# A decoder layer on eight cores: a new order of the first loads, the first norm's inputs and the slot queries moved into the last quad, weights stored as slabs

## The chip, the cores and the metric

The kernel runs on the 8 cores of one Trainium2 chip. Each core computes one of the eight batch elements (512 tokens of 512 channels) and shares no data with the others. The metric is the device time in microseconds of the slowest core. A core has five engines that run beside each other and meet at semaphores: TensorE (PE), VectorE (DVE), ScalarE (ACT), GpSimd (POOL) and SyncE (SP). Here SP issues the loads and stores, and ScalarE's queue issues the reads that bring the bands back (below). Each engine works through its own list strictly in order; a wait at the head of a list holds all that stands behind it.

## What is computed

All in float32:

```
x  = layernorm(x + attn(x))            # 16 heads of 32
x  = layernorm(x + xattn(x, ctx))      # 16 heads of 64, causal mask
x  = layernorm(x + ffn(x))

attn:   scores = (q.k + q.E[l-r] + k.E[l-r]) / sqrt(32)     # E: 1023 distances, 32 wide
        h = softmax(scores) v @ Wo + bo + x;  layernorm(h) * gamma + beta
xattn:  softmax(mask(q k / 8)) v @ Wo + bo                  # q from x, k and v from ctx
ffn:    o = slots + mha(slots, x, x)                        # 16 slots, d_W*, 16 heads of 32
        for each of the 16 experts, on its own slot row:
            h = layernorm(o_e) * g + b
            o_e += (silu(h W1 + b1) * silu(h Wg + bg)) W2 + b2     # 512 -> 2048 -> 512
        mha(x, o, o)                                        # c_W*
```

## The kernel before

The program runs five phases one behind the other; at the end of each, all engines meet at a barrier. `keep` is a buffer of four tiles of 1 MB that outlives the phases, `kept(keep, i)` is its tile i.

**self_attention.** The 16 heads are worked in four quads of four heads. A quad has 16 ticks: tick i is head i // 4 of the quad and tile of 128 query rows i % 4. The loop over g runs from -2 to 4; g = -2 and -1 are the opening, in which the work ahead of quad 0 is done, and g = 4 is the drain. At tick i of quad g:
- TensorE computes a score (`score`, L220 and L222: q.k plus the position term of k), the transposition of an earlier tile of probabilities (`turn`, L233), and `bands`, the position terms q.E and k.E, for the tile that lies LEAD = 13 ticks ahead (L248, L252). Between these it projects q and k of the quad after the next one (Q_AT, K_AT; L272), v of the next (V_AT), and, spread over the ticks by the table KV_AT, k and v of the later cross-attention from the context (`project_kv`, L320).
- A band has 640 columns for 512 keys and must be sheared, each row shifted by one: ScalarE copies it out of PSUM (`stage`, L389), SP writes it to DRAM (`write`, L160), and ScalarE's queue reads it back with a skewed address (`read_k`, `read_q`, L418). The lead of these reads is RK_LEAD, RQ_LEAD = 6, 5 ticks.
- VectorE adds the position term and finds the maximum (L535), ScalarE takes the exponential (`softexp`, L378), VectorE the reciprocal (L542), GpSimd multiplies the tile by it (`norm`, L619), TensorE transposes it, VectorE copies it out (`pt_out`, L552). `cx_out` (L562) adds the context sum of a half quad into `ctx1`.
- TensorE and VectorE need both operands of q and k split in a high and a low part ("hi", "lo"), stacked in `a_qs` and `a_ks`; for quad 0 VectorE stacks both, for later quads GpSimd the high ones.
- `project_rows` multiplies finished quads of `ctx1` with Wo, for the first norm, at the ticks of ROWS_AT counted from the end of the last quad (0 is the first tick of the drain). ROWS_DONE = 2 of the four quads are done there.

**first_norm.** SP loads x by tile, the transposed slot queries, d_Wq (1 MB), d_WkT (1 MB), eight pieces of the cross-attention's b_wq, and more. TensorE finishes the row projections (`project`), computes the slot queries (`queries`, L721) and multiplies d_WkT into them (`folded`). GpSimd adds bo and beta to x (`add_bo`, L781; `add_beta`). VectorE sums (L801), takes statistics, normalises (L821), takes statistics again. TensorE transposes the rows and makes the first queries of the cross-attention.

**cross_attention.** Eight pairs of heads; each pair has eight ticks (four row tiles of 128, 256, 384 and 512 columns by two heads). A pair's scores (L1015) go to VectorE (maximum) and ScalarE (exponential), and are transposed by TensorE (`turn`, L1024) not yet normalised. The context is scaled afterwards: VectorE spreads the inverses (`spread`), TensorE transposes them (`inverses`, L1049), ScalarE copies the raw context (`cx_raw`), VectorE multiplies (`cx_scale`, L1159), ScalarE adds a bias (`cx_out`). GpSimd has nothing to do here.

**second_norm_and_slots** computes the second norm and the slots' attention. **experts_and_tokens** runs the 16 experts with their 12 MB of weights each: per expert e, `wide` (W1, Wg; L1650) and `narrow` (W2; L1680). A tile of weights is loaded again for expert e + 2 when the product that read it has ended; after the experts comes the last attention of the tokens over the slots.

The lines that the change touches most, as they stand before:

```
Q_AT, K_AT, HI_AT = {6: [0], 7: [1], 8: [2, 3]}, {14: [0, 1, 2, 3]}, [9, 15]
V_AT, V_OUT_AT = {0: [0], 1: [1, 2], 2: [3]}, 2
RK_LEAD, RQ_LEAD = 6, 5
ROWS_AT = {0: [0, 1], 1: [2, 3], 2: [4, 5], 4: [6, 7]}
```

## Time and profile before

| | |
|---|---|
| device time, median of 3 runs | 1104.89 us (1098.56 to 1106.47) |
| the profiled execution's own time | 1106.43 us |
| its span, core 0 (the cores: 1095.0 to 1104.6) | 1104.6 us |
| busy: PE / DVE / ACT / POOL | 787.7 / 316.8 / 247.2 / 155.8 us |
| mean granted clock of TensorE, as a share of full speed | 0.846 |
| moved by DMA | 308.19 MB, mean 279 GB/s |
| HBM read / written | 266.51 / 40.89 MB |

The page's view in 40 slices of 27.6 us shows how different the phases are (tenths of a slice; DMA is the share of the 16 engines, GB/s what they moved):

```profile
PE   4888998988678799889885555545654555455787
DVE  3424575645536476423210000000000000000015
PEclk9988999988795899999997677876777767676999
DMA  9599999999829711239899999999999999999991
GB/s 262 155 297 302 310 310 306 308 282 318 269 68 321 253 49 31 93 99 313 300 335 341 339 340 344 342 339 342 342 347 343 341 340 348 340 349 344 308 330 57
```

Slices 1 to 12 are the self-attention, slices 12 and 13 hold the first norm, 14 to 17 the cross-attention, 18 and 19 the slots, and from slice 20 on it is the experts, with the last attention in the last two. Busy TensorE counts the time from a matmul's start to its modelled end. Names such as `keep<-in_x` read: into the program's buffer `keep` from the input `x`.

### The profile page before, as it was taken

What the parts mean: (1) busy time and instruction counts of PE and PEld (TensorE: products, weight loads), DVE (VectorE), ACT (ScalarE), POOL (GpSimd) and SP (SyncE); (2) the same over time, 40 slices, a digit from 0 to 9 for tenths busy, and PEclk for the clock granted to TensorE, in tenths of its full rate; (3) what the DMA queues carried; (4) which work ended last, traced back from release to release, by engine and by line L of the source; (5) the groups of instructions that cost most, each with busy time, mean ns of one, the idle gap of its engine ahead of it and who ended that gap; (6) DMA issues with size and microseconds to landing.
All of it is one profiled execution on the core that took longest, in us unless ns stands there. A gap on an engine that the chain in (4) does not pass through costs nothing. (4 is left out here: it accounts for less than half of the span.)

```text
span 1104.6 us, 12061 instructions; the slowest of 8 cores (1095.0 to 1104.6 us)
## 1 busy us (share of the span) xinstructions
PE 787.7 (71%) x4490; PEld 418.1 (38%) x4490; DVE 316.8 (29%) x847; ACT 247.2 (22%) x536; POOL 155.8 (14%) x137
## 2 busy tenths in 40 slices
PE   4888998988678799889885555545654555455787
PEld 2575776766447355436331111111111111111334
DVE  3424575645536476423210000000000000000015
ACT  1445556555212555213000000000000000000003
POOL 0015464654523000010000000000000000000101
PEclk9988999988795899999997677876777767676999
DMA  9599999999829711239899999999999999999991
GB/s 262 155 297 302 310 310 306 308 282 318 269 68 321 253 49 31 93 99 313 300 335 341 339 340 344 342 339 342 342 347 343 341 340 348 340 349 344 308 330 57
DMA packets 65545, 308.19 MB, mean 279 GB/s; under 512 B 6912, under 2 KB 7296, under 8 KB 58704
## 3 DMA queue, kind: packets, MB, share of 16 engines
q1 hardware_dynamic: 47472, 270.72, 74.0%
q10 hardware_dynamic: 18016, 36.70, 11.2%
q8 instruction: 36, 0.59, 0.2%
q14 instruction: 21, 0.17, 0.1%
HBM read 266.51 MB, written 40.89 MB: 278 GB/s over the span
## 5 line engine op out<-in xcount | busy, mean ns | idle before, releaser
L619 POOL TENSOR_SCALAR a_sc<-a_sc,a_inv 128x512 f32<-128x512 f32 x64 | 101.7, 1590 | 100.7 <-DVE a_inv L542 94.8
L1801 DVE COPY ctx<-d_ps_u 128x512 f32<-128x512 f32 x16 | 11.1, 692 | 341.1 <-PE d_ps_u L1650 341.1
L1979 POOL TENSOR_TENSOR tok<-tok,first_wg 128x512 f32<-128x512 f32 x4 | 4.9, 1266 | 538.2 <-DMA first_wg<-in_c_bo 538.2
L1916 ACT ACTIVATE ctx<-d_ps_u 128x512 f32<-128x512 f32 x16 | 9.6, 597 | 308.9 <-PE d_ps_u L1650 308.9
L1650 PE MATMUL d_ps_u<-next_wg,first_hT 128*32 128x512 f32 x256 | 42.9, 833 | 41.7 <-DMA next_wg<-in_e_Wg 41.7
L1680 PE MATMUL d_ps_p<-first_w,ctx 128*32 128x512 f32 x256 | 43.0, 833 | 36.1 <-DMA first_w<-in_e_W 34.5
L1650 PE MATMUL d_ps_u<-first_wg,first_hT 128*32 128x512 f32 x256 | 41.5, 807 | 38.1 <-DMA first_wg<-in_e_Wg 38.1
L1680 PE MATMUL d_ps_p<-keep,ctx 128*32 128x512 f32 x256 | 43.3, 830 | 33.6 <-DMA keep<-in_e_W 32.0
L1650 PE MATMUL d_ps_u<-first_w,first_hT 128*32 128x512 f32 x256 | 43.8, 847 | 30.6 <-DMA first_w<-in_e_W 28.6
L389 ACT ACTIVATE a_stage_q<-rows_sums 128x640 f32<-128x640 f32 x64 | 45.1, 705 | 87.7 <-PE rows_sums L252 54.2
L552 DVE COPY a_pt<-a_ps_t 128x512 f32<-128x512 f32 x64 | 44.1, 689 | 65.7 <-PE a_ps_t L233 64.9
L1650 PE MATMUL d_ps_u<-next_w,first_hT 128*32 128x512 f32 x256 | 40.6, 792 | 28.8 <-DMA next_w<-in_e_W 28.0
L378 ACT ACTIVATE a_sc<-a_sc,a_mx 128x512 f32<-128x512 f32 x64 | 46.4, 725 | 31.3 <-DVE a_mx L535 19.8
L233 PE MATMUL a_ps_t<-a_ident,a_sc 128*128 128x128 f32 x256 | 43.5, 298 | 11.3 <-DVE a_pt L552 11.2
L535 DVE CUSTOM_DVE_ANT_0 a_sc<-a_ps_s,a_rq 128x512 f32<-128x512 f32 x64 | 44.2, 690 | 23.1 <-PE a_ps_s L222 15.2
L1820 DVE COPY ctx<-d_ps_p 128x512 f32<-128x512 f32 x16 | 11.1, 692 | 137.4 <-PE d_ps_p L1680 137.4
L389 ACT ACTIVATE a_stage_k<-rows_sums 128x640 f32<-128x640 f32 x64 | 44.8, 701 | 0.0
L1920 ACT ACTIVATE d_act_e<-d_act_in 128x32 f32<-128x32 f32 x16 | 3.7, 229 | 183.3 <-DVE d_act_in L1804 183.3
L233 PEld LDWEIGHTS a_ps_t<-a_ident,a_sc 128*128 128x128 f32 x256 | 33.9, 154 | 28.0 <-issue 19.7
L222 PE MATMUL a_ps_s<-a_ident,a_rk 128*128 128x128 f32 x256 | 42.1, 291 | 0.0
L248 PE MATMUL rows_sums<-a_eq,a_qs 128*128 128x384 f32 x64 | 28.9, 452 | 17.4 <-ACT a_stage_q L389 17.3
L272 PE MATMUL a_ps_c<-a_xT,keep 128*128 128x512 f32 x56 | 30.7, 680 | 12.3 <-DMA keep<-in_a_wq 12.3
(243 smaller groups left out, 1325.0 us busy)
## 6 DMA issues: line engine op xcount, KB each, us to landing
first_w<-in_e_W SPq DMA_DIRECT2D x16, 4096.0 KB, 67.5
first_wg<-in_e_Wg SPq DMA_DIRECT2D x8, 4096.0 KB, 67.3
next_w<-in_e_W SPq DMA_DIRECT2D x7, 4096.0 KB, 67.4
next_wg<-in_e_Wg SPq DMA_DIRECT2D x7, 4096.0 KB, 67.5
keep<-in_e_W SPq DMA_DIRECT2D x6, 4096.0 KB, 67.6
band_q<-a_stage_q SPq DMA_DIRECT2D x64, 272.0 KB, 7.0
band_k<-a_stage_k SPq DMA_DIRECT2D x64, 272.0 KB, 10.1
a_rk<-band_k ACTq DMA_DIRECT2D x16, 1024.0 KB, 10.9
```

Of the source, the lines that this page charges most:

```text
L222: mm = pe.matmul(out[:, r * P:(r + 1) * P], rk[(HQ * g + h) % RK][:, r, t * P:(t + 1) * P], ident[:, :], is_transpose=True, start=False, s ...
L233: mm = pe.transpose(ps_t[:, r * P:(r + 1) * P], sc[i % SC][:, r * P:(r + 1) * P], ident[:, :])
L248: pe.matmul(ps_q[:, 0:384], qs[j % 2][:, h, rows], eq[:, w:w + 384], start=True, stop=True)
L272: mm = pe.matmul(projected(g, which), (wq, wk)[which][:, k, j * P:(j + 1) * P], xT[:, k, :], start=(k == 0), stop=(k == K4 - 1))
L378: act.activation(sc[n][:, :], sc[n][:, :], ACT.Exp, bias=mx[:, n:n + 1], scale=-1.0, accum_out=sm[:, i:i + 1]).then_inc(sem["a_exped"], 1)
L389: act.activation(st[h % 2][:, t, :], src, ACT.Copy).then_inc(sem[f"a_{kind}_staged"], 1)
L535: dve.tensor_tensor_reduce(out=sc[n][:, :], in0=ps_s[i % 2][:, :], in1=rq[rn][:, i % 2, :], scale=-SCALE_A, scalar=BIG, op0=ALU.add, op1=A ...
L552: dve.tensor_copy(pt[:, h % 2, :, t * P:(t + 1) * P], ps_t[:, :].rearrange("p (r n) -> p r n", r=T4)).then_inc(sem["a_pt_out"], 1)
L619: pool.tensor_scalar(sc[i % SC][:, :], sc[i % SC][:, :], inv[:, i:i + 1], None, ALU.mult).then_inc(sem["a_normed"], 1)
L1650: mm = pe.matmul(ps_u[32 * f:32 * f + 32, i, :], hT[:, k, e:e + 32], w[:, k, f * 512:(f + 1) * 512], start=(k == 0), stop=(k == K4 - 1))
L1680: mm = pe.matmul(ps_p[32 * f:32 * f + 32, :], prod[:, c * FQ + f, :], w2[j][:, 4 * f + c, :], start=(c == 0), stop=(c == FC // FQ - 1))
L1801: dve.tensor_copy(pre[:, 1, :], ps_u[:, 1, :]).then_inc(sem["d_pre_g"], 1)
```

## The change

The edits, in the order of the program:
- **First loads.** Wq, Wk and Wv of the self-attention are stored on the host as four slabs, one for each quad; the slab of quad 0 (256 KB) is loaded first, the three others of each behind the tables.
- **Opening.** VectorE still makes the table of q's positions, ScalarE the first two of the three steps of k's (`table_k`); GpSimd stacks the high parts of quad 0 as well. v of quad 0 is projected at ticks 10 to 12 of g = -1 rather than at the start of quad 0's own turn (V0_AT), and the cross-attention's k and v of the opening begin at tick 4. Head 0's band is written in two halves. SP writes a band ahead of the store of k or v in the same tick group. ScalarE's queue reads q's first half 6 ticks ahead, k 5, q's second half 4.
- **Quads.** Wo, bo, gamma, beta, ident, the slots' queries and two small tables are loaded at the start of the third quad; the four tiles of x at its third head; d_Wq behind the last band's write.
- **Last quad.** TensorE computes the slot queries at tick 6, VectorE spreads them at tick 7. GpSimd computes beta - bo and x + bo (four tiles) at ticks 8 to 12 (`residual`). Three of four quads of the row projections are done there, twelve of them at ticks 8 to 14 (negative keys in ROWS_AT).
- **First norm.** The loads and sums that were moved are gone; GpSimd adds beta - bo to x + bo. b_wq's pieces 4 to 7 are loaded first, 0 to 3 into the place of x when it has been read. `folded` goes in two halves; `fill` adds two matmuls with no use of their result between the transpositions.
- **Cross-attention.** GpSimd multiplies each tile of exponentials by its inverse ahead of the transposition; `spread`, `inverses`, `cx_raw` and `cx_scale` are gone.
- **Slots and experts.** Fewer fillers; the sum `ob` moved behind the norm's first operations; W1 of the third expert (e = 2) is loaded in four pieces, each as soon as the first expert's product has read its part; the wait for `d_set` moved behind the first two products.
- **Slabs.** ctxT, all d_ and c_ weights and both Wo are stored so that each of the 128 partitions reads one run of 8 KB; before, it read four of 2 KB.

The core of the diff:

```diff
...
-RK_LEAD, RQ_LEAD = 6, 5
+READ_LEADS = (6, 5, 4)
 GROUPS = 4
-ROWS_AT = {0: [0, 1], 1: [2, 3], 2: [4, 5], 4: [6, 7]}
-ROWS_DONE = 2
+ROWS_AT = {-8: [0], -7: [1], -6: [2, 3], -5: [4, 5], -4: [6, 7], -3: [8, 9], -2: [10, 11]}
+ROWS_DONE = 3
+QUERIES_AT, SPREAD_AT = 6, 7
+X_AT = {8: [0], 9: [1], 10: [2], 11: [3], 12: [4]}
...
                 for h in range(HQ):
-                    if inside(g + 1):
-                        store_kv(g + 1, h)
+                    if (g, h) == (QUADS - 2, 0):
+                        load_norm()
+                    if (g, h) == (QUADS - 2, 2):
+                        load_rows()
+                    if (g, h) == (QUADS - 1, 0):
+                        load_slot_query()
                     if inside(g + 1):
                         write(g + 1, (j + 1) % 4, h)
-                    if h == 1 and g == QUADS - 1:
-                        load_norm()
+                        store_kv(g + 1, h)
...
+            def load_slot_query():
+
+                sp.wait_ge(sem["a_kv_ready"], 4 * QUADS)
+                settle()
+                sp.dma_start(d_wq, dr["d_wq"]).then_inc(sem["na_slots_in"], 16)
...
+            def queries():
+
+                pe.wait_ge(sem["na_slots_in"], 64)
+                pe.wait_ge(sem["a_kv_out"], 4 * QUADS)
+                for m in range(K4):
+                    for k in range(K4):
+                        mm = pe.matmul(ps_o[:, m * NS:(m + 1) * NS], d_wq[:, k, m * P:(m + 1) * P], sqT[:, k, :],
+                                       start=(k == 0), stop=(k == K4 - 1))
+                mm.then_inc(sem["a_slots_q_ready"], 1)
...
                 for i in range(NT):
                     for n in ROWS_AT.get(NT * (g - QUADS) + i, []):
                         project_rows(n)
+                    if (g, i) == (QUADS - 1, QUERIES_AT):
+                        queries()
                     if inside(g):
                         score(g, j, i)
...
+            def residual(n):
+
+                if n == 0:
+                    pool.wait_ge(sem["na_const_in"], 80)
+                    pool.wait_ge(sem["na_x_in"], 64)
+                    pool.sem_inc(sem["a_pool_waited"], 1)
+                _, bo, _, beta, _ = norm_tiles(keep)
+                if n == 0:
+                    pool.tensor_tensor(beta, beta, bo, ALU.subtract).then_inc(sem["na_xb"], 1)
+                else:
+                    pool.tensor_tensor(x_rows[:, n - 1, :], x_rows[:, n - 1, :], bo, ALU.add).then_inc(sem["na_xb"], 1)
...
             def turn(n, i):
 
-                pe.wait_ge(sem["b_exped"], NP * n + i + 1)
+                pe.wait_ge(sem["b_normed"], NP * n + i + 1)
...
+        @block.gpsimd
+        def _(pool):
+            def norm(n, i):
+
+                if i % 4 == 0:
+                    pool.wait_ge(sem["b_inverse"], 2 * n + i // 4 + 1)
+                    pool.sem_inc(sem["b_pool_waited"], 1)
+                tile = sc[n % 2][i][:, 0:width(i)]
+                pool.tensor_scalar(tile, tile, inv[n % 2][:, i:i + 1], None, ALU.mult).then_inc(sem["b_normed"], 1)
...
-                if e >= 2:
+                if e == 2:
+                    for k in range(K4):
+                        sp.wait_ge(sem["d_first_chunk" if k < K4 - 1 else "d_wide"], k + 1 if k < K4 - 1 else 1)
+                        settle()
+                        sp.dma_start(w1[j][:, k, :], dr["w1"](e)[:, k, :]).then_inc(sem[f"d_w1_in{j}"], 16)
+                elif e > 2:
...
```

What SP's list holds at the start, before. `keep` is the buffer of the weights, `a_xT` the transposed x:

```order
L187 DMA a_xT<-in_xT 128x512
L188 DMA keep<-in_a_wq 128x512
...
L191 DMA a_emask<-in_emask 128x4
L193 DMA a_pt<-in_dist_rev 128x1024
L193 DMA a_pt<-in_dist_fwd 128x1024
L194 DMA keep<-in_a_wk 128x4x512
L195 DMA keep<-in_a_wv 128x4x512
L196 DMA a_ident<-in_ident 128x128
L197 DMA a_bk<-in_b_bk 128x8
L198 DMA keep<-in_ctxT 128x4x512
L200 DMA a_okv<-in_b_wkv 128x1024 x2
```

And now (of the pieces of x and Wq before, one of four stands above):

```order
L234 DMA keep<-in_a_wq 128x512
L239 DMA a_xT<-in_xT 128x512
L241 DMA a_cols<-in_a_cols 128x12
L239 DMA a_xT<-in_xT 128x512 x3
L234 DMA keep<-in_a_wk 128x512
L243 DMA a_emask<-in_emask 128x4
L245 DMA a_pt<-in_dist_rev 128x1024
L245 DMA a_pt<-in_dist_fwd 128x1024
L234 DMA keep<-in_a_wv 128x512
L247 DMA a_ident<-in_ident 128x128
L234 DMA keep<-in_a_wq 128x1536
...
L251 DMA keep<-in_ctxT 128x2048
```

The first two megabytes now hold x and one quarter of each weight; the other quarters (of which Wq's is shown) stand ahead of the context.

SP's list at the end of the self-attention, before. `band_q` and `band_k` are the DRAM buffers, the two branches are the phase's end:

```order
L167 DMA v<-a_kv 128x512
L160 DMA band_q<-a_stage_q 128x1x544 x4
L160 DMA band_k<-a_stage_k 128x1x544 x4
L184 DMA keep<-in_attn_Wo 128x4x512
L184 DMA keep<-in_attn_bo 128x512
L184 DMA keep<-in_attn_ln_gamma 128x512
L184 DMA keep<-in_attn_ln_beta 128x512
L184 DMA keep<-in_ident 128x128
L79 UNCONDITIONAL_BRANCH
L688 UNCONDITIONAL_BRANCH
L690 DMA tok<-in_x 128x512
```

And now, from the third head of the third quad on:

```order
L229 DMA keep<-in_x 128x512 x4
L185 DMA band_q<-a_stage_q 128x1x544 x4
L185 DMA band_k<-a_stage_k 128x1x544 x4
L192 DMA k<-a_kv 128x512
L185 DMA band_q<-a_stage_q 128x1x544 x4
L185 DMA band_k<-a_stage_k 128x1x544 x4
L192 DMA v<-a_kv 128x512
L222 DMA keep<-in_d_Wq 128x2048
L90 UNCONDITIONAL_BRANCH
L789 UNCONDITIONAL_BRANCH
L794 DMA next_w<-in_d_WkT 128x2048
```

Wo and its rows went ahead, x moved out of the next phase to two heads from the end, and d_Wq stands alone behind the last writes.

TensorE's list in the last quad now, from tick 5 to tick 8 (in the list of before, the same three rows, then L220, L222 and L233, repeat with nothing between them until the drain; the projections lie there):

```order
L273 MATMUL a_ps_s<-a_ks,a_qs 128x512
L275 MATMUL a_ps_s<-a_ident,a_rk 128x128 x4
L286 MATMUL a_ps_t<-a_ident,a_sc 128x128 x4
L394 MATMUL rows_sums<-keep 128x16 x16
L273 MATMUL a_ps_s<-a_ks,a_qs 128x512
L275 MATMUL a_ps_s<-a_ident,a_rk 128x128 x4
L286 MATMUL a_ps_t<-a_ident,a_sc 128x128 x4
L273 MATMUL a_ps_s<-a_ks,a_qs 128x512
L275 MATMUL a_ps_s<-a_ident,a_rk 128x128 x4
L286 MATMUL a_ps_t<-a_ident,a_sc 128x128 x4
L407 MATMUL rows_sums<-keep,ctx 128x512
```

L394 is the slot queries, which stand ahead of the score of tick 6; L407 is the first row projection, ahead of the score of tick 8.

## Rows read from the trace of the kernel before

**Rows 1.** Busy time by stage: stretch, length, engines (xinstructions), PEclk, DMA share, GB/s
```profile
0.00:64.00 64.00, 42.81 (x171) 27.19 (x172) 21.63 (x42) 20.45 (x32) 0.19 (x4) 0.95 0.77 212
64.00:301.00 237.00, 203.16 (x1244) 155.44 (x1243) 126.21 (x304) 120.88 (x243) 123.86 (x107) 0.92 0.99 306
301.00:321.00 20.00, 17.14 (x76) 10.01 (x74) 10.59 (x24) 3.26 (x8) 7.83 (x5) 0.83 0.02 7
321.00:360.00 39.00, 29.92 (x136) 24.71 (x136) 18.73 (x44) 9.65 (x22) 10.97 (x8) 0.69 0.91 286
360.00:485.00 125.00, 114.52 (x552) 59.25 (x552) 65.25 (x216) 52.30 (x153) 0.00 (x0) 0.96 0.28 91
485.00:538.00 53.00, 46.08 (x340) 30.88 (x340) 18.45 (x45) 13.38 (x23) 4.94 (x4) 0.94 0.95 302
538.00:1104.00 566.00, 334.08 (x1974) 110.65 (x1974) 55.99 (x173) 27.24 (x57) 8.04 (x9) 0.78 0.95 324
```

**Rows 2.** Timeline of the opening: start, us, engine, line, out<-in (PEq, SPq, ACTq: queues)
```profile
12.32 6.36 PE L272 MATMUL a_ps_c<-a_xT,keep 128*128 128x512 f32 x8 [12.32 <-DMA keep<-in_a_wq]
...
28.84 1.10 PE L320 MATMUL rows_sums<-keep,a_okv 128*128 128x512 f32 x2 [0.69 <-DMA a_okv<-in_b_wkv]
...
31.12 0.74 PE L248 MATMUL rows_sums<-a_eq,a_qs 128*128 128x384 f32 x1
...
54.36 0.38 ACTq L418 DMA_DIRECT2D a_rk<-band_k  x1
```

**Rows 3.** DMA issues of the run: operands, count, KB each, median us to landing
```profile
keep<-in_attn_Wo SPq DMA_DIRECT2D x1, 1024.0 KB, 14.5
tok<-in_x SPq DMA_DIRECT2D x4, 256.0 KB, 9.2
```

**Rows 4.** Timeline of the last quad, of TensorE, SP, ScalarE, GpSimd and VectorE
```profile
282.09 0.77 PE L220 MATMUL a_ps_s<-a_ks,a_qs 128*128 128x512 f32 x1
...
278.15 0.66 SPq L184 DMA_DIRECT2D keep<-in_attn_Wo  x1
...
287.16 0.37 ACTq L418 DMA_DIRECT2D a_rk<-band_k  x1
...
311.70 1.57 POOL L619 TENSOR_SCALAR a_sc<-a_sc,a_inv 128x512 f32<-128x512 f32 x1 [0.30 <-POOL a_sc L619]
...
319.10 0.76 DVE L562 SCALAR_TENSOR_TENSOR ctx<-a_ps_c,a_cols,ctx 64x512 f32<-64x512 f32 x1
```

**Rows 5.** Timeline of the first norm, of TensorE, GpSimd and VectorE
```profile
331.99 7.01 PE L721 MATMUL first_q<-next_w 128*128 128x16 f32 x32 [3.60 <-DMA next_w<-in_d_Wq]
...
332.86 1.27 POOL L781 TENSOR_TENSOR na_h<-tok,keep 128x512 f32<-128x512 f32 x1 [5.52 <-DMA tok<-in_x]
...
335.58 1.57 DVE L821 SCALAR_TENSOR_TENSOR na_h<-na_h,na_st,keep 128x512 f32<-128x512 f32 x1
...
346.15 0.73 DVE L821 SCALAR_TENSOR_TENSOR na_h<-na_h,na_st,keep 128x512 f32<-128x512 f32 x1
```

**Rows 6.** Timeline of the cross-attention, of TensorE and VectorE
```profile
428.86 0.93 PE L1015 MATMUL rows_sums<-b_k,b_qT 64*128 64x128 f32 x8
...
435.07 0.60 PE L1049 MATMUL b_ps_c<-first_ident,b_invb 128*128 128x128 f32 x4
435.51 0.82 PE L1024 MATMUL b_ps_t<-first_ident,b_sc 128*128 128x128 f32 x6
...
440.30 0.93 PE L1015 MATMUL rows_sums<-b_k,b_qT 64*128 64x128 f32 x8
...
482.86 0.69 DVE L1159 TENSOR_TENSOR next_w<-b_ps_c,next_w 128x512 f32<-128x512 f32 x1 [8.78 <-PE b_ps_c L1049]
```

**Rows 7.** One line in the quads: duration ns min/median/max
```profile
L535 DVE CUSTOM_DVE_ANT_0 a_sc<-a_ps_s,a_rq x64: 673/692/693, 73.4 to 308.7; 128x512 f32<-128x512 f32 x64
```

**Rows 8.** Busy time at the start of the experts; columns as in rows 1
```profile
530.00:540.00 10.00, 7.13 (x52) 5.26 (x54) 4.27 (x14) 0.29 (x1) 0.00 (x0) 1.00 0.90 328
540.00:550.00 10.00, 8.83 (x64) 2.73 (x56) 1.25 (x5) 2.11 (x3) 0.00 (x0) 0.83 0.80 264
```

397 lines of the change are left out of this document (206 added, 191 removed).

## The prediction, made before the changed kernel had run

> **What bounds the kernel now.** I read the busy time by stretches first [rows 1]: five phases run one behind the other, cut here into seven stretches, each with its own limit. From 538 us to the end the 16 DMA engines are 0.95 busy at 324 GB/s while TensorE is busy 334 of 566 us: the experts' weights arrive as fast as they can, and this stage keeps its length whatever the engines do. So a gain has to come from ahead of 538 us, or from a gap in that stream. From 64 to 301 us (quads of the self-attention) DMA is 0.99 busy at 306 GB/s: that stage is bound by the bytes that it moves too, with TensorE close behind (203 of 237 us). The first 64 us have DMA at 0.77, which is 14.7 us of idle engines. From 301 to 321 us DMA is idle (0.02) and the last four ticks drain through the engines. From 321 to 360 us the first norm moves 286 GB/s with a cold TensorE (0.69). The cross-attention, 360 to 485 us, is TensorE's (114.5 of 125 us, DMA 0.28). The slots, 485 to 538 us, have DMA at 0.95 again. The second thing I read was the timeline of each engine at the seams between these stages, for who is late there.
>
> **The opening.** Before, the first matmul starts at 12.32 us, when all four chunks of a 1 MB weight are in; the first band matmul starts at 31.12. The first read of a band is issued at 54.36 [rows 2]. After, TensorE needs a quarter of that weight (256 KB) and the first matmul can start about 8 us earlier; the table of k moves from VectorE to ScalarE and the copies of the high parts to GpSimd, so the first band matmul can come near 21 to 22 us. But from tick 4 on TensorE waits, in order, for the context and the first cross-attention weights, ahead of which stand as many bytes as before: they were in at 28.84 us [rows 2]. So bands 0 and 1 gain 9 us, and bands 2 and up only what the value projections in front of them took, about 2 us at the end of head 1. What helps beside this: half of head 0's writes are out before the second half is staged, so the write of head 0 lands some 6 us earlier and its read goes out at about 48 us. In bytes: 6.4 us earlier, with 0.5 MB less moved by then (1.7 us at 306 GB/s), gives 4.7; the write queue is also no longer held by the k/v stores in front of it. I take **-6.0 us**, between -3 and -8.
>
> **The quads.** Wo, the three rows of the first norm, the identity and x are now loaded in the third quad (1.05 + 0.79 + 0.07 + 1.05 = 2.95 MB by the sizes in [rows 3]). The DMA engines have nothing free there (0.99), so at 306 GB/s these cost 9.6 us ahead of the last head; before, 1.9 MB of them ran behind the last write, beside the last read. I take **+9.0 us**, between +6 (TensorE, which is 0.86 busy there, hides some of it) and +9.6.
>
> **The last quad.** This is where I expect the gain to be given back. d_Wq (1 MB) is issued on SP's queue right behind the writes of the last head. Those are issued until 278.15 and land at 287.16, when ScalarE's read goes out that waited for them [rows 4]. Whatever stands behind them in the same queue cannot land before; with its own 1.05 MB at 306 GB/s (3.4 us) d_Wq is in at 290.6. The slot queries want it at tick 6, whose score starts at 282.09 on TensorE [rows 4]. TensorE takes its work in order, so the score of tick 6, its softmax, and ScalarE's read of head 3, which stands behind that softmax, wait with it. The queries are 32 matmuls that took 7.01 us in a stage whose granted clock was 0.69 [rows 1, 5]; I take 5.5 here, so they end at 296.1. The score, VectorE's sum, the softmax and the reciprocal, each some 0.7 us, put the normalisation of tick 6 at 298.9. From there GpSimd sets the pace: ten normalisations of 1.57 us with 0.30 between them, and now five residual sums between them, each like the 1.27 us of the first norm [rows 4, 5] with a 0.10 gap: 18.7 + 6.9 us, end at 324.5, where the last one ended at 311.70 + 1.57 = 313.3. That is +11.2. Behind it the four groups of row projections that stood in the last ticks are gone, 1.7 us of TensorE in the drain before the last context sum at 319.10: **+9.5 us**. The bounds: without a stall at tick 6 the last head's read, which now shares DMA with nothing, comes in some 6 us earlier, and the drain is shorter, -6.5; with queries of the full 7 us +11.
>
> **The first norm.** Before, x arrives late: the second tile is added to bo at 332.86 by GpSimd, before VectorE can sum it, and the queries of the slots occupy TensorE from 331.99 [rows 5]. The stage takes 39 us [rows 1]. After, its first sum needs only one row of projections: 1.2 us in. VectorE then works without DMA: about 4.3 us a tile (sum, statistics, two fused operations of 0.73, statistics again), where the first two fused ones cost 1.57 as they lie beside GpSimd [rows 5]. That is 2.7, then 5.1 and twice 4.2, then 3.0 and 1.2, in all 20.4 us. Behind it stand six dependent steps (normalising, transposition, copy out, query, the stage's end, the next one's start), each like one pass of 0.73: 4.5 us by estimate; the folded product that ScalarE copies out in between costs at most 1.3: 26.2 us. **-12.5 us** (39 - 26.2 = 12.8, rounded down for starts of engines), between -10 and -14.
>
> The Trainium skill, SBUF — State Buffer, section "Who interferes with whom", says that a VectorE instruction with two SBUF inputs is held up by a GpSimd instruction that reads SBUF. By it the 1.57 us against 0.73 of [rows 5] is the lock of the shared port, and the trace agrees.
>
> **The cross-attention.** The four transpositions of the inverses per pair go: 0.44 us of TensorE from 435.07 to 435.51 [rows 6] in each of five pairs of 11.44 us (428.86 to 440.30), 2.2, and 0.9 in the tail; and behind the last context, where VectorE still scales at 482.86 and ScalarE adds the bias after it, one ScalarE pass remains of three steps: 2.0 us. That is 5.1. In place of it the transposition waits for GpSimd, which now normalises all eight tiles of a pair: the trace has it for 512 columns alone, 1.57 us [rows 4]; by width (128 to 512, twice each) that is between 7.9 us a pair if its cost is proportional to the columns and 12.6 if it is flat; I take 8.1, near the first, as the other engines' passes of this stage go with their width. The last two tiles come just as TensorE wants them. **-4.5 us**, between 0 and -6.
>
> **Slots and experts.** Filler matmuls behind the last transposition go from twelve instructions to four, and the wait for three small VectorE operations in front of the first expert moves behind it; but VectorE's sum for the residual now comes later, so the first transposition does too. W1 of the third expert is asked for by quarters, each behind the quarter of the product that frees its part of the tile; before, all of it waited for the whole product, and the DMA engines idled 1.0 us in 530 to 540 and 2.0 in 540 to 550 [rows 8]. As the stream of weights sets the end, this stage can gain only these 3 us: **-2.5 us**, between -1 and -3. Larger rows in the weight loads change nothing: both sizes run at the same rate while the engines are full.
>
> **The sum.** -6.0 + 9.0 + 9.5 - 12.5 - 4.5 - 2.5 = -7.0 us on the profiled execution of 1106.43, so 1099.4. That execution lies 1.5 us above the median of the runs, 1104.89; against the median it is **1098 us**.
>
> **The rivals.** About 1% (11 us) is what a measurement of this kernel can tell from no change; faster and slower mean beyond that.
>
> 1. No stall in the last quad: d_Wq lands ahead of tick 6. For it: SP has nothing else to do there, and the writes in front might land earlier with other reads beside them. Against it: the 5 us between 282.09 and 287.16. The term becomes -6.5 instead of +9.5: 1082 us.
> 2. The opening gives nothing, since all heads behind the second are bound by DMA anyway and the last of the first loads arrives when it did. Against it: 14.7 us of idle DMA there. The change does not do there what it says: 1104 us.
> 3. Slower: GpSimd's normalisation in the cross-attention and VectorE's work exclude each other. VectorE is busy 65.25 us in eight pairs, 8.2 each, GpSimd 8.1: together 16.3 against 11.4 now, +4.9 for each of eight pairs, 1137 us. It decides from the point where a pair takes over 11.4 us. Against it: in the quads both ran beside each other, and VectorE's sum kept 692 ns in its median and 693 at most [rows 7].
>
> By the same page's rule the operations of VectorE in that stage, with at most one input in SBUF, would not be held; the copies could be if they ran in a mode of two ports.
>
> **Chances.** The forecast has 0.50, with its own range 1090 to 1106; rival 1 0.27, rival 2 0.14, rival 3 0.06, and 0.03 for what I don't see. Of faster than 1%, 0.25 comes from rival 1 and 0.15 from the lower end of the forecast: 0.40. Slower is rival 3: 0.06. The rest, 0.54, is within 1%. The range that leaves out 2 in 10 runs from rival 1, 1080, to above rival 2, 1108.
>
> **What would show it.** In the profile after: first band matmul near 22 us and first read near 48; the last head's scores start later than 305 us with a TensorE wait for a DMA in front of the slot queries (rival 1: no such wait, scores of the last head before 297); GpSimd back to back from there on; the first norm in 26 us; the cross-attention at 120 us; no dip of DMA at the start of the experts. I am wrong if d_Wq is in by tick 6, if the quads take their 2.95 MB without getting longer, or if the cross-attention's transpositions wait for GpSimd.

## The result, and the profile after

The changed kernel takes 1119.70 us (median of 4 runs, 1116.96 to 1122.49) against 1102.08 us of the kernel before, which ran again beside it. The ratio is 1.0158, with a 95% interval of 1.0106 to 1.0210: 1.6% slower. I had forecast 1098 us and a range of 1080 to 1108, and had given 0.06 to slower by over 1%.

The head of the page after (busy time, and the slices of 28.0 us that answer to the view shown of before):

```profile
span 1120.7 us, 12096 instructions; the slowest of 8 cores (1098.7 to 1120.7 us)
...
PE 797.2 (71%) x4464; PEld 424.9 (38%) x4464; DVE 302.0 (27%) x821; ACT 246.6 (22%) x530; POOL 235.4 (21%) x218
...
PE   4999999847296889898886554654555554565877
DVE  5135465624235456614210000000000000000005
PEclk8788889968778799998998667777677667667989
DMA  8599999988921951028999999999999999999981
GB/s 262 170 321 308 326 276 323 307 240 241 299 80 59 319 189 49 28 84 270 329 345 346 343 349 347 348 345 341 350 342 351 346 349 347 346 349 333 325 281 40
```

TensorE is busy no less than before (797.2 us against 787.7); where the added time went is read from its waits. In the GB/s row two slices of the third quad fall to 240 and 241, and the hole with little DMA at the end of the self-attention is now two slices long (80 and 59) where it was one (68). The busy time by the stretches of [rows 1]:

```profile
64.00:301.00 237.00, 198.29 (x1166) 154.19 (x1164) 116.55 (x280) 117.19 (x230) 112.77 (x99) 0.84 0.98 294
301.00:321.00 20.00, 10.47 (x49) 9.90 (x50) 2.36 (x7) 0.81 (x2) 1.42 (x1) 0.54 0.33 88
...
538.00:1104.00 566.00, 341.70 (x2142) 117.19 (x2141) 54.06 (x164) 19.85 (x43) 6.79 (x7) 0.78 0.97 334
```

From 64 to 301 us 78 matmuls fewer are done than before (1166 against 1244): the kernel is late already there, though DMA is as busy (0.98). From 301 to 321 VectorE, ScalarE and GpSimd all but stand still.

The page shows the slowest core, which was core 0 before and core 5 after, and the cores of one execution differ by 20 us. So I took the start of the same operation from each core's timeline and the median of the eight cores. In this table, and wherever one kernel is compared with another, times of events are such medians, in us from the span's start, unless a core is named or a row is shown. The median core lost 10.6 us. The slowest lost 16.1 in the two profiled executions, and the runs 17.6; how far the slowest core lies behind the median one is not explained here.

| event | before | after | difference |
|---|---|---|---|
| first band matmul | 30.4 | 23.2 | -7.2 |
| k-band read of head 0 issued | 52.7 | 49.5 | -3.2 |
| of head 11 | 224.2 | 219.7 | -4.5 |
| of head 12 | 238.4 | 251.4 | +13.1 |
| of head 14 | 269.2 | 284.9 | +15.7 |
| of head 15 (the last) | 283.3 | 313.6 | +30.2 |
| last context sum | 317.9 | 346.1 | +28.2 |
| first score of the cross-attention | 358.0 | 376.9 | +18.9 |
| first filler product of the slots' stage | 489.3 | 502.9 | +13.6 |
| first expert product | 533.9 | 549.8 | +15.9 |
| end of the span | 1100.1 | 1110.7 | +10.6 |

Two jumps make the loss: 17.6 us between heads 11 and 12, and 14.5 us between the reads of heads 14 and 15. The largest pieces that come back are 9.3 us in the first norm and 5.3 in each of the cross-attention and the experts, and that is not enough.

**The first jump.** SP's timeline of the slowest core, in the third quad (start, us, queue, line, operation):

```profile
213.59 0.92 SPq L192 DMA_DIRECT2D v<-a_kv  x1
214.62 0.40 SPq L212 DMA_DIRECT2D keep<-in_attn_Wo  x1
...
217.34 0.49 SPq L213 DMA_DIRECT2D keep<-in_sqT  x1
217.87 5.69 SPq L214 DMA_DIRECT2D slot_cols<-in_d_cols  x1
223.61 1.89 SPq L216 DMA_DIRECT2D slot_cols<-in_hmask  x1
225.61 10.84 SPq L185 DMA_DIRECT2D band_q<-a_stage_q  x4
236.56 4.79 SPq L185 DMA_DIRECT2D band_k<-a_stage_k  x4
241.47 1.34 SPq L192 DMA_DIRECT2D k<-a_kv  x1
```

Six of the eight loads are issued in 0.4 to 0.5 us each; then the issue of one of 6 KB takes 5.7 us and that of the four pieces of a band 10.8, where it took 2.6 to 5.9 in the kernel before. The store of k comes last, 27 us after the first load. ScalarE, and behind it TensorE, wait for exactly that store, on the same core:

```profile
247.93 0.69 ACT L518 ACTIVATE a_kv<-rows_sums,a_bk 128x512 f32<-128x512 f32 x1 [14.15 <-DMA k<-a_kv]
```

```profile
248.67 3.78 PE L383 MATMUL rows_sums<-a_okv,keep 128*128 128x128 f32 x16 [14.21 <-ACT a_kv L518]
269.80 0.69 PE L301 MATMUL rows_sums<-a_eq,a_qs 128*128 128x384 f32 x1 [5.95 <-ACT a_stage_q L461]
```

The second row is the same kind of wait, for a store of v (6.8 us on ScalarE), by way of its staging, behind the loads of x. On the eight cores ScalarE waits 11.9 to 17.6 us for the store of k (median 13.6) and 4.5 to 7.7 for that of v; in the kernel before ScalarE waits for no such store from 60 us on, on any core.

**The second jump.** SP, then ScalarE's queue, then TensorE, in the last quad:

```profile
284.92 7.51 SPq L185 DMA_DIRECT2D band_k<-a_stage_k  x4
292.55 1.39 SPq L192 DMA_DIRECT2D v<-a_kv  x1
294.05 1.55 SPq L222 DMA_DIRECT2D keep<-in_d_Wq  x1
```

```profile
319.52 0.37 ACTq L501 DMA_DIRECT2D a_rq<-band_q  x1
321.68 0.37 ACTq L490 DMA_DIRECT2D a_rk<-band_k  x1
```

```profile
309.92 7.01 PE L394 MATMUL rows_sums<-keep 128*128 128x16 f32 x32 [18.39 <-DMA keep<-in_d_Wq]
```

TensorE wants the slot queries at 291.5 (309.9 less 18.4), 2.6 us before d_Wq is even issued. On the eight cores this wait is 15.9 to 18.4 us. The last head's read stands behind the softmax of tick 6 on ScalarE and goes out at 321.7, 27.6 us after d_Wq was issued.

A part of this comes back in the same quad. The kernel before had the last head's read beside 1.9 MB of loads; now nothing large is beside it. From its issue to its landing, on the slowest core before and after:

```profile
a_rk<-band_k ACTq DMA_DIRECT2D x1, 1024.0 KB, 12.9
```

```profile
a_rk<-band_k ACTq DMA_DIRECT2D x1, 1024.0 KB, 7.0
```

The medians of the eight cores are 14.8 and 5.2 us. TensorE waited for this read on every core before (0.5 to 7.4 us) and waits on none now.

### The profile page after: what moved, and what is told of

Same layout as the page of the kernel before. It is cut to its first block and busy times, and to the rows that moved or that the text cites. A ratio compares the mean times of both kernels' runs of the same rounds, so it can differ in the third digit from the quotient of the medians.

```text
span 1120.7 us, 12096 instructions; the slowest of 8 cores (1098.7 to 1120.7 us)
## 1 busy us (share of the span) xinstructions
PE 797.2 (71%) x4464; PEld 424.9 (38%) x4464; DVE 302.0 (27%) x821; ACT 246.6 (22%) x530; POOL 235.4 (21%) x218
## 5 line engine op out<-in xcount | busy, mean ns | idle before, releaser
L1863 DVE COPY ctx<-d_ps_u 128x512 f32<-128x512 f32 x16 | 11.1, 692 | 337.2 <-PE d_ps_u L1709 337.2
L461 ACT ACTIVATE a_stage_q<-rows_sums 128x640 f32<-128x640 f32 x64 | 45.1, 704 | 87.5 <-PE rows_sums L305 87.1
L1709 PE MATMUL d_ps_u<-first_w,first_hT 128*32 128x512 f32 x256 | 43.3, 839 | 28.5 <-DMA first_w<-in_e_W 27.3
L383 PE MATMUL rows_sums<-a_okv,keep 128*128 128x128 f32 x256 | 38.9, 306 | 14.3 <-ACT a_kv L518 14.2
L1882 DVE COPY ctx<-d_ps_p 128x512 f32<-128x512 f32 x16 | 11.1, 692 | 138.1 <-PE d_ps_p L1743 138.1
L383 PEld LDWEIGHTS rows_sums<-a_okv,keep 128*128 128x128 f32 x256 | 37.9, 220 | 21.0 <-ACT a_kv L518 15.2
L380 PE MATMUL rows_sums<-keep,a_okv 128*128 128x512 f32 x64 | 40.5, 730 | 5.7 <-ACT a_kv L521 3.0
L1234 POOL TENSOR_SCALAR next_w<-next_w,b_inv 128x128 f32<-128x128 f32 (+3 forms) x32 | 34.1, 1083 | 42.1 <-DVE b_inv L1200 42.1
## 6 DMA issues: line engine op xcount, KB each, us to landing
a_rk<-band_k ACTq DMA_DIRECT2D x16, 1024.0 KB, 11.9
```

The lines of the kernel that those rows point to most:

```text
L380: mm = pe.matmul(ps_o[:, :], okv[c][:, 0, n, :], oc[:, n, :], start=(n == 0), stop=(n == K4 - 1))
L383: mm = pe.matmul(ps_o[:, n * P:(n + 1) * P], oc[:, k, n * P:(n + 1) * P], okv[c][:, 1, k, :], start=(k == 0), stop=(k == K4 - 1))
L461: act.activation(st[h % 2][:, t, :], src, ACT.Copy).then_inc(sem[f"a_{kind}_staged"], 1)
L1234: pool.tensor_scalar(tile, tile, inv[n % 2][:, i:i + 1], None, ALU.mult).then_inc(sem["b_normed"], 1)
L1709: mm = pe.matmul(ps_u[32 * f:32 * f + 32, i, :], hT[:, k, e:e + 32], w[:, k, f * 512:(f + 1) * 512], start=(k == 0), stop=(k == K4 - 1))
L1863: dve.tensor_copy(pre[:, 1, :], ps_u[:, 1, :]).then_inc(sem["d_pre_g"], 1)
```

## The experiments

Each was built on the changed kernel, where nothing else is said, and timed beside the kernel before on its own chip; the ratio is to that, with its 95% interval. The changed kernel itself has 1.0158 (1.0106 to 1.0210).

**Where the loads stand in SP's list.** Edit:

```diff
-                    if (g, h) == (QUADS - 2, 0):
-                        load_norm()
-                    if (g, h) == (QUADS - 2, 2):
-                        load_rows()
...
                         write(g + 1, (j + 1) % 4, h)
                         store_kv(g + 1, h)
+                    if (g, h) == (QUADS - 2, 0):
+                        load_norm()
+                    if (g, h) == (QUADS - 2, 2):
+                        load_rows()
```

Expected: 

> The changed kernel, with one thing moved: the loads of the first norm's constants (third quad, first head) and of x (third quad, third head) are issued behind the band write and the k or v store of the same head, not ahead of them. In the changed kernel the band read of head 12 is 32 us behind that of head 11, where 15 is usual, and TensorE waits 14.2 us there. Theory A (place in SP's list: eight loads stand ahead of the writes and the store on which ScalarE waits): the step from head 11 to head 12 falls from 32 to 18-20 us, head 13 and 14 keep theirs, and the whole is 8 to 14 us faster than the changed kernel, 1106 to 1112 us. Theory B (bytes: 1.9 MB and 1.05 MB in a stage whose DMA is full cost the same wherever they stand): the step only moves one head on, head 14 is read at the same time as in the changed kernel within 3 us, and the time stays at 1119. My own prediction of +9 us for the quads was of kind B.

Measured: ratio 1.0104 (1.0037 to 1.0170). The interval overlaps that of the changed kernel, so the traces have to decide. The step from head 11 to 12 fell from 31.7 to 19.6 us, as A wants, but the next one grew from 18.0 to 24.9, and head 14 was read 8.1 us late instead of 15.7. So neither theory holds alone: about half of the delay was the place, and the other half moved on by one head. There the next store pays: ScalarE waits 0.5 to 6.9 us for the store of k, and 9.3 to 16.8 for that of v behind it. The last quad is 4.9 us longer than in the changed kernel (last context sum +25.5 to the kernel before).

**The store ahead of the write, in the quads.** Edit: `store_kv(g + 1, h)` ahead of `write(...)` for g >= 0.

Expected: 

> The changed kernel, with the store of k or v for the cross-attention issued ahead of the band write of the same head in the four quads (as before the change; the opening keeps the new order). TensorE's 14.2 us of waiting in the third quad end with ScalarE's copy of a k/v product, which waits for a store of k. Theory C (the store lands late because it stands behind the write): that wait falls below 5 us, the second one of 6.8 us in the same quad goes as well, and the kernel is 8 to 15 us faster than the changed one, 1105 to 1112. If A holds alone (the eight loads ahead of everything), the wait stays above 9 us, as the store itself stands behind the loads still: 1114 to 1119.

Measured: 1.0110 (1.0067 to 1.0154), which overlaps the changed kernel's interval too. TensorE's wait fell to 7.9 us on the slowest core, but that core is the best case: ScalarE's wait for the store of k, 13.6 us in the median of the cores before this edit, is 9.6 with it (7.8 to 14.1), which is what A alone asks for. The wait for the store of v is gone on every core, which is C's part. Head 14 is 8.5 us late. From head 11 to 14 this edit saves 5.6 us, the place of the loads 6.4, and both together (below) 14.0.

**d_Wq ahead of the last write.** Edit: `load_slot_query()` at (QUADS - 2, 3), ahead of the write, instead of (QUADS - 1, 0).

Expected: 

> The changed kernel, with the load of d_Wq moved from behind the last head's band write to ahead of it. In the changed kernel TensorE stands still for 18.4 us at tick 6 of the last quad until d_Wq lands. Theory: the load lands some 13 us earlier (a band write and its store went ahead of it), the wait falls to 3-6 us, the last head is written 2-3 us later, and the kernel gains 8 to 13 us: 1106 to 1112. Rival: the read of the last head is late by itself (it waits for the last write, which landed no earlier than d_Wq), so the wait only moves from the slot queries to the last head's scores: gain under 4 us, 1115 to 1119.

Measured: 1.0026 (0.9989 to 1.0062), with the last context sum 15.3 us behind the kernel before instead of 28.2. The row that answers to the one of 18.39 us:

```profile
291.32 7.01 PE L394 MATMUL rows_sums<-keep 128*128 128x16 f32 x32 [5.50 <-DMA keep<-in_d_Wq]
```

The theory holds in place, and in size but for a little: the wait lies within 3 to 6 us, and the ratio fell by 1.3% (14.5 us, where 8 to 13 were expected). That is the worth of one load's place in the queue.

**All three.**

Expected: 

> The three edits together: loads of the norm's constants and x behind writes and stores, stores ahead of writes in the quads, d_Wq ahead of the last write. If the causes are separate and are the whole of the loss, the 17 us at head 12 fall to about 3 and the 15 us of the last quad to about 3: 1119 - 26 = 1093 us, faster than the kernel before (1102). If bytes set the quads (theory B), 1105 to 1110.

Measured: 0.9975 (0.9944 to 1.0006), 1101.24 us: the loss is gone, but 1093 is missed. Head 14 is read 3.0 us late. As it was 3.1 us early at head 11, 6.1 us are left. They are not shown to be the loads' bytes alone: on all eight cores ScalarE still waits for the store of v behind the first group of loads, 5.7 to 17.9 us, a wait that the kernel before does not have. They do go with the loads being there, as the run with all loads behind the last write will show. In the last quad TensorE waits again, since d_Wq, issued at 267.8 on the slowest core behind four loads of x, landed 18.9 us later:

```profile
286.67 7.01 PE L398 MATMUL rows_sums<-keep 128*128 128x16 f32 x32 [9.46 <-DMA keep<-in_d_Wq]
```

**The loads alone, in the kernel before.** Edit, to the kernel before: `load_norm()` at (QUADS - 2, 0), ahead of store and write.

Expected: 

> The kernel before the change, with one thing taken from the change: the loads of Wo, bo, gamma, beta and ident (1.9 MB) are issued at the first head of the third quad ahead of its store and write, not behind the last write. Theory (place and bytes of these loads make the delay at head 12): the read of head 12 comes 8 to 14 us later than before the change, some of it is made up until head 14 (5 to 8 us late), and as the last read no longer shares DMA with these loads 2 us are given back: the kernel is 2 to 7 us slower than before. Rival (the order of store and write is needed for it as well): head 12 is at most 6 us late, and the kernel is within 2 us of before.

Measured: 0.9994 (0.9948 to 1.0040), no change. Head 12 came 10.2 us late, 13 to 15 each 7.0 to 7.4, and the last context sum 0.3 us early: the last read, with nothing beside it, gave back all that the delay had cost. Its landing took 6.0 us in the median of the cores, against 14.8 in the kernel before. The theory had the delay right and gave too little back. So the loads' early place alone, with the store still ahead of the write and nothing late in the last quad, loses nothing in all.

**Small loads in the opening.** Edit: `d_cols` and `hmask` ahead of the context's load.

Expected: 

> The changed kernel with two small loads (d_cols, 128 rows of 12 numbers, and hmask, 128 rows of 4) moved from the third quad to the opening, ahead of the context. In the changed kernel SP's queue shows 5.7 and 1.9 us for their issue in the third quad, where large loads take 0.5, and the band write behind them begins 5.6 us after its last tile is staged. Theory small (the small loads themselves hold the queue): the write starts 5 to 8 us earlier, the store behind it too, TensorE's wait of 14.2 us falls to 6-9, and the kernel is 5 to 8 us faster than the changed one (1119.7): 1112 to 1115. Theory ring (the queue is held by the bytes that stand ahead of it, whichever load comes next has to wait): the waiting moves to the first of the band writes and the time stays within 2 us of the changed kernel's.

Measured: 1.0158 (1.0108 to 1.0208), on a chip on which the kernel before took 1112.73 us. From head 11 to 14 63.5 us against 65.2 in the changed kernel. The waiting belongs to what stands ahead in the queue, not to the small loads.

**The queries later.** Edit, to the kernel of all three edits:

```diff
-QUERIES_AT, SPREAD_AT = 6, 7
+QUERIES_AT, SPREAD_AT = 10, 11
```

with the row projections from tick 12 on.

Expected: 

> The kernel of the three edits together (1101.2 us), with the slot queries at tick 10 of the last quad instead of tick 6, their spreading at tick 11 and the row projections from tick 12 on (four of the twelve in the drain). In the three-edit kernel TensorE still waits 9.5 us for d_Wq and then needs 7.0 us for the queries. Theory: d_Wq has landed by tick 10, as the last head's read paces those ticks anyway; the wait goes and the queries lie beside waiting for the read: 8 to 12 us faster, 1089 to 1093. Rival: the last head's read sets the end, and TensorE's wait was parallel to it: 0 to 3 us faster, 1098 to 1101.

Measured: 0.9951 (0.9913 to 0.9989). But the last context sum comes at 327.7 where the kernel of the three edits has 327.3, so this part of it gained nothing. The rival is right that TensorE's wait cost nothing there, and the difference of the two ratios lies within their intervals.

**All loads behind the last write.**

Expected: 

> The kernel of the three edits together, with all loads for the first norm and the slot queries (d_Wq, Wo and its rows, x) behind the last band write, d_cols and hmask in the opening, the queries at tick 13, the row projections in the last tick and the drain, and GpSimd's residual sums in the drain. So the quads move no byte more than before the change. Theory: of the loss of 20 us in the quads nothing is left (head 14 is read 3 us ahead of before, where the three-edit kernel has it 3 us behind), the last quad ends no later than before, and the gains of the opening, the first norm and the cross-attention all count: 1083 to 1090 us. Rival: the loads land too late for tick 13, since each takes 10 to 16 us to land, and TensorE waits up to 8 us for them: 1092 to 1098.

Measured: 1.0024 (0.9986 to 1.0062). Head 14 is 1.0 us early where 3 were expected. It was the slower chip, on which head 11 was read 0.8 us late already; from head 11 to 14 this kernel needs 43.2 us, and the kernel before 45.1. No core waits for a store there. So with no load in these heads nothing of the delay is left. But the last context sum is 11.1 us late. TensorE of core 4 and the DMA issues from 275 to 345 us on the same core show why:

```profile
299.76 0.80 PE L275 MATMUL a_ps_s<-a_ks,a_qs 128*128 128x512 f32 x1 [10.12 <-DMA a_rk<-band_k]
```

```profile
a_rk<-band_k ACTq DMA_DIRECT2D x1, 1024.0 KB, 21.8
```

Neither theory nor rival: not the queries wait (d_Wq was there), but the last read, which took 21.8 us beside 4 MB of loads (18.5 to 23.9 on the eight cores).

**The same, gated.** Edit: SP waits for the last reads of q and k ahead of these loads. The queries also go from tick 13 to 14, the row projections wholly into the drain, and the fillers of the first norm are out:

```diff
                     if (g, h) == (QUADS - 1, 0):
+                        sp.wait_ge(sem[f"a_rk{(H - 1) % RK}"], 16 * ((H - 1) // RK + 1))
+                        sp.wait_ge(sem["a_rq2"], 16 * 2 * QUADS)
                         load_slot_query()
                         load_norm()
                         load_rows()
```

Expected: 

> The kernel with all loads late, but these loads now wait until the last head's band reads have landed; the slot queries stand at tick 14, their spreading at 15, the row projections in the drain; no extra matmuls in the first norm. In the kernel with the loads behind the last write TensorE waits 10.1 us for the last head's read, which took 21.8 us to land beside them (median before 11.9 in the changed kernel). Theory (the last read and the moved loads share the DMA engines): the wait falls below 5 us, the last context sum comes 5 to 9 us earlier than there, and the kernel is 0.5 to 1.0% faster than the one before. Rival (TensorE and GpSimd set the drain, with 7 us of queries on top): the last context sum comes at most 3 us earlier, ratio to before 0.998 to 1.001.

Measured: 0.9925 (0.9897 to 0.9953). The last context sum is 8.4 us ahead of the kernel before and 19.5 ahead of the ungated one. Of the 19.5, 6.8 are there at head 11 already, ahead of anything that was edited between the two, which ran on different chips; from the read of head 15 on it is 12.7, still more than the theory asked. The last read takes 6.0 us instead of 20.9 (medians), so the shared DMA is shown. TensorE waits 4.8 us for it, and 6.8 for d_Wq at tick 14, on the slowest core.

**The fillers of the first norm.** Edit: `fill(2)` out, four matmuls in all.

Expected: 

> The changed kernel without the two extra matmuls (fill) that stand in TensorE's list after the first and second tile's query in the first norm. I had predicted -12.5 us for the first norm and forgot these; the two traces show -9.3 us from the last context sum to the first score of the cross-attention. In the changed kernel VectorE's last operation of the norm ends at 377.4 us, but the last transposition begins only at 381.7, behind 1.9 us of fill. Theory (the fillers lie on the path): the stage is 1.5 to 4 us shorter, and the kernel 1 to 4 us faster than the changed one. Rival (they keep TensorE's clock up, and without them the stage's matmuls and the first pairs run at the lower level): the stage is no shorter or up to 3 us longer.

Measured: 1.0214 (1.0177 to 1.0251), no faster. From the last context sum to the first score 26.7 us instead of 30.8, which is all that the theory wanted. But the cross-attention takes 131.1 us instead of 126.0 from its first score to the slots' first filler, and the slots' stage up to the first expert 50.5 instead of 46.9. TensorE of the slowest core stands still twice with no releaser named:

```profile
397.08 1.66 PE L1089 MATMUL rows_sums<-b_k,b_qT 64*128 64x128 f32 x8 [8.49 <-issue]
...
537.12 0.41 PE L1408 MATMUL f_ps_s<-next_wg,keep 128*32 128x16 f32 x15 [3.84 <-issue]
```

Both have a cause in the trace. The first matmul is a score of the third pair, which needs that pair's k. SP issues this load behind 2 MB of Wo, and it lands 20.1 us later, at 396.99:

```profile
376.85 0.33 SPq L1050 DMA_DIRECT2D b_k<-k  x1
```

```profile
b_k<-k SPq DMA_DIRECT2D x1, 256.0 KB, 20.1
```

On all eight cores of all sixteen kernels this matmul starts 0.09 us after that landing. With the fillers the load lands at 398.2 (median of the cores), and without them at 398.2 too, though the first score came 5.5 us earlier. So the 4.1 us that the fillers take in the first norm are waited for anyway, in the cross-attention.

The second stop is in three kernels without the fillers (this one, the gated one and the one that follows), on 18 of their 24 cores, 3.8 to 5.0 us long, each time behind the same instruction: 113 of a group of 128 matmuls have run. It is on no core of the thirteen other kernels. In each of the 18 stops one transfer of 16 KB of instructions falls into the stop, and TensorE goes on 1.3 to 1.5 us after its end. On the same core as above, the first part of the group, and the transfer as the DMA view of 534.7 to 535.8 us has it (queue, kind, packets, MB, share):

```profile
532.14 1.14 PE L1408 MATMUL f_ps_s<-next_wg,keep 128*32 128x16 f32 x113 [0.34 <-DVE next_wg L1476]
```

```profile
q8 instruction: 1, 0.02, 5.3%
```

The best version at hand without them did worse too: with the three edits, queries at tick 10 and small loads early, expected: 

> The kernel of the three edits with the queries at tick 10 (ratio 0.9951 to before), plus the two small loads in the opening and without the extra matmuls in the first norm. If the extra matmuls cost 1.5 to 3 us and the small loads only wait for what is ahead of them, the ratio to before is 0.992 to 0.994; if the small loads hold the queue themselves, 0.988 to 0.991.

 Measured: 1.0005 (0.9970 to 1.0040), against 0.9951 (0.9913 to 0.9989) with them, on another chip and with the small loads in their old place; these intervals overlap a little.

Is it the place in TensorE's list? Edit, to the kernel without fillers: `fill(2, 256)` to `fill(6, 128)` at the start of the slots' stage.

Expected: 

> The changed kernel without the extra matmuls in the first norm (1.0214 to before), but with four more of the same kind at the start of the slots' stage, so that TensorE's list has as many instructions from there on as in the changed kernel. Theory P (the stall of 3.8 to 4.7 us comes from the place of the instructions in TensorE's list): the stall is gone, the slots' stage is back at 46 us, the cross-attention stays 3 to 5 us longer: ratio 1.016 to 1.019. Rival W (it comes from what the extra matmuls do to the clock or to the order of transfers in the stages in between): the stall and the 50 us stay: 1.020 to 1.025.

Measured: 1.0104 (1.0055 to 1.0153), faster than P's range. On no core is there a stop without a releaser of over 2 us in the slots' stage, which is back at 45.0 us; the wait for k in the cross-attention stays (8.3 us on the slowest core). Theory P holds for the slots' stop and W falls: four more matmuls ahead of it, and it is gone. Of the rest of the gain over the kernel without fillers, 4.9 us lie in the experts, which no edit touched; the two ran on different chips.

**Gated, with the fillers.**

Expected: 

> The kernel with the loads gated behind the last head's reads (ratio to before 0.9925), with the two extra matmuls after each of two queries of the first norm put back (four matmuls in all). All three kernels without them took 3 to 4 us longer in the slots' stage, where TensorE stands still for 3.8 to 4.7 us with nothing named that it waits for, in one-row matmuls; none of those with them shows it. Theory: the stall goes, the first norm gets 3 us longer, the cross-attention 2 to 3 us shorter: ratio 0.988 to 0.991. Rival (the stall is not tied to them): ratio 0.992 to 0.996.

Measured: 0.9830 (0.9795 to 0.9865), 1086.83 us over 6 runs: 1.7% faster than the kernel before, 3.2% faster than the changed one, and better than the 0.988 to 0.991 that I had expected. By the medians of the cores it ends only 2.0 us ahead of the gated kernel without fillers (slots' stage 46.8 us instead of 50.0, the first norm 1.2 longer); as the two ran on different chips, the rest of the 0.0095 between their ratios is not explained. It has the change but for the place of the loads, of the queries, of the row projections and of GpSimd's residual sums, and for the order of store and write in the quads. On its slowest core the two waits that carry the argument are now

```profile
274.53 0.80 PE L277 MATMUL a_ps_s<-a_ks,a_qs 128*128 128x512 f32 x1 [4.43 <-DMA a_rk<-band_k]
...
288.68 6.50 PE L398 MATMUL rows_sums<-keep 128*128 128x16 f32 x32 [0.17 <-DMA keep<-in_d_Wq]
```

**The cross-attention of before, in the changed kernel.**

Expected: 

> The changed kernel with the cross-attention of before (context scaled by transposed inverses, nothing for GpSimd). I predicted -4.5 us for this part, and the two traces show 5.3 us less between the first score of the cross-attention and the first matmul of the slots (median of eight cores). Theory: this run is 3.5 to 6 us slower than the changed kernel, 1123 to 1126, and VectorE's operations in the cross-attention have the same durations in both. Rival 3 of the prediction (GpSimd's normalisation and VectorE exclude each other): this run is faster than the changed kernel.

Measured: 1.0244 (1.0160 to 1.0327). Beside the run with the small loads early, on the same chip, the cross-attention takes 134.1 us from its first score to the slots' first filler instead of 129.4: the new form is worth 4.7 us. (The ratios differ by more, 0.0086 or 9.5 us, but both intervals cover that.) VectorE's copies of 512 columns in the cross-attention, in the changed kernel with GpSimd at work beside them, and in this one without:

```profile
L1208 DVE COPY first_w<-b_ps_t 128x512 f32<-128x512 f32 x16 | 10.6, 687 | 3.3 <-PE b_ps_t L1100 3.3
```

```profile
L1244 DVE COPY first_w<-b_ps_t 128x512 f32<-128x512 f32 x16 | 10.3, 685 | 1.0 <-PE b_ps_t L1101 1.0
```

No exclusion, and TensorE waits 0.2 us in all for GpSimd's tiles there.

## Why the prediction was wrong

By the medians of eight cores, term by term (us):

| term | predicted | measured | from |
|---|---|---|---|
| opening | -6.0 (-3 to -8) | -4.5 | head 11's read |
| quads | +9.0 (+6 to +9.6) | +20.2 | head 11 to 14 |
| last quad | +9.5 (-6.5 to +11) | +12.5 | head 14 to the last context sum |
| first norm | -12.5 (-10 to -14) | -9.3 | last context sum to the first score |
| cross-attention | -4.5 (0 to -6) | -5.3 | to the slots' first filler |
| slots and experts | -2.5 (-1 to -3) | -3.0 | +2.3 to the first expert, -5.3 behind |
| sum | -7.0 | +10.6 | |

The sum of the terms is off by 17.6 us.

**The quads** are the step that failed, with 11 of the 17.6 us. I priced the moved loads by their bytes at the stage's rate, +9.0, and it cost 20.2. Bytes alone may well cost what I said: 1.9 MB in the kernel before made heads 13 to 15 some 7 us late, where 6.2 come out at 306 GB/s, but part of that was a wait for a store too (2.1 to 6.2 us on seven of the eight cores). What I left out is in the opening's part on SP: I listed that stores now follow the writes and counted that as a gain for the opening, and never asked who waits for a store. The buffer of the k/v products is free only when its store has landed, ScalarE needs the buffer at its place in the list, TensorE needs ScalarE. Eight loads ahead of one write and one store turned into 14 us of a standing TensorE. Of the 20.2 us, 6.4 go when the loads stand behind write and store, 5.6 when the store stands ahead of the write, 14.0 with both, and all of it in the old order with no load there. I had given this term no upper end beyond its bytes, though what waits behind the moved loads should have set it.

**The last quad.** The path was right: d_Wq late, the queries wait, ScalarE's read with them, then GpSimd all but back to back (on the slowest core from 319.6 to 348.0, 28.5 us, where I had 25.6 from 298.9). Two numbers of the stall were too small. I let d_Wq land 12.5 us after the issue of what stood in its place [rows 4], while the same kind of load took 14.5 in [rows 3], and took 15.8 here; and I took its issue from the old trace, 3.9 us ahead of tick 6, while the delays of the third quad had pushed SP's list back by more than TensorE's (16 against 9 us). The stall was 18.4 us instead of 8.5 (16.9 in the median of the cores), the queries 7.0 instead of 5.5. That is 10 to 11 us more than my sum had, and yet the term was off by 3.0 alone. That is luck: a gain that my sum put at nothing made up for most of it. The last head's read, now with nothing beside it, landed 9.6 us sooner after its issue (14.8 to 5.2), and I had counted this only in the lower bound. The 1.7 us that I took off for the row projections did not come: from the last normalisation's end to the last context sum it is 6.4 us, and was 5.9.

**The first norm.** VectorE's part was right (357.7 to 377.4, 19.8 us where I had 20.4). Behind it I counted six dependent steps and 1.3 us for the folding, and left out the fillers on TensorE, which stand in the same list; on the slowest core the last transposition begins behind them, 4.2 us after VectorE's end, and without them the stage is 4.1 us shorter:

```profile
377.26 0.16 DVE L926 SCALAR_TENSOR_TENSOR na_st<-na_st 128x1 f32<-128x1 f32 x1
```

```profile
379.93 1.88 PE L849 MATMUL na_ps_f<-keep 128*128 128x512 f32 x4
381.65 0.60 PE L843 MATMUL na_ps_y<-keep,tok 128*128 128x128 f32 x4
```

**The opening** gained 7.2 us at the first band matmul, at 23.2 where I had 21 to 22, and 3.2 at the first read. On the slowest core that matmul waits for VectorE's last step of the table of k, so this table sets it, and what is gained ahead of the first read is lost at the context's products, as I had argued for the later heads:

```profile
22.46 0.69 PE L301 MATMUL rows_sums<-a_eq,a_qs 128*128 128x384 f32 x1 [8.13 <-DVE a_ek L570]
...
28.85 3.75 PE L380 MATMUL rows_sums<-keep,a_okv 128*128 128x512 f32 x4 [2.77 <-DMA a_okv<-in_b_wkv]
```

**Cross-attention, slots, experts.** GpSimd's normalisations took 69.3 us in eight pairs, 8.7 each where I had 8.1, and still the term came out in its range. Slots and experts came near their -2.5 by luck. The slots' stage lost 2.3 us where I saw no loss; its granted clock is 0.91 instead of 0.98 (medians of the eight cores), but that the fewer fillers are the reason is not shown. The dip of [rows 8] at the first expert is gone: DMA is at 0.98 from 557 to 567 us. But the 5.3 us of the experts are not shown to be the change's. From the first expert product to the end the unchanged code took 566.2 us in the kernel before and 559.9 in the one with the loads alone; the changed code took 560.9 in the changed kernel, and 566.2 on the slower chip.

**The rivals.** Rival 1 (no stall) fell at once. Rival 2 (no gain in the opening) is false: 4.5 us, well short of the 14.7 of idle DMA there. Rival 3, the only one on the slower side, named the wrong place. The true one would have been: the moved loads hold the store for which ScalarE waits, decided from the point where the store lands later than the next product of its kind. With 0.06 on slower I had also taken for sure that three unproven gains of 19.5 us would stand against two losses of which I knew one only by a lower bound.

## What to carry to other kernels

Before a load is moved to an earlier place in a queue, list what stands behind it, and for each of these who waits for its landing; with megabytes already waiting, one more in front turns into a wait of the whole chain, and the price is that wait, not the bytes. The same loads can be nearly free in an idle hole a few us later: gated behind the last transfer on the critical path, and with the work that needs them moved back, the change went from 1.6% slower to 1.7% faster. A stage that is made shorter may only wait longer at the next load, so look for that load first. And where the profile names no releaser, compare the landings of the loads that the instruction needs, and the transfers of instructions, with the time at which it starts.

## What the runs showed that I had not expected

- **Behind megabytes in one queue a small transfer is as late as a large one.** On the slowest core, median us from issue to landing from 180 to 350 us in the changed kernel (KB each, us):

```profile
keep<-in_attn_Wo SPq DMA_DIRECT2D x1, 1024.0 KB, 14.1
...
slot_cols<-in_d_cols SPq DMA_DIRECT2D x1, 6.0 KB, 23.0
```

  The Trainium skill, DMA: Bandwidth & Descriptors, section "Queues, rings and completion order", says that each DMA engine takes a queue's descriptors in ring order; the 23.0 us of a load of 6 KB agree with that.
- **Four matmuls without use pay for themselves**, though they stand on the path. The 4.1 us that they take are waited for anyway, for the k of the third pair. Without them TensorE stops for 3.8 to 5.0 us two stages later, and the stop goes when as many are put in ahead of it (slots' stage 50.5 to 45.0 us). The Trainium skill, Runtime: NRT & Kernel Launch, section "Instruction fetch mechanics", says that instructions come in blocks of 256 and that crossing into a new block is mostly hidden. Here it was not hidden in 18 cases, in which a 16 KB transfer of instructions ended 1.3 to 1.5 us before TensorE went on. Why this transfer came late in some lists and not in others is open.
- **The third pair of the cross-attention waits for its k in every kernel**: 1.9 to 5.7 us before, 1.8 to 6.6 after, 4.6 to 5.4 in the best kernel, and 6.1 to 11.4 in the four kernels without the fillers of the first norm (eight cores each). The load stands behind 2 MB of Wo in SP's list. In the best kernel its place is the next thing to try; no run here does.
